# A multi-layer transformer block on one core: the experts' phase placed in one block and one memory map with the gated linear attention

### What does this kernel compute?

```python
# x: 4 x 1024 tokens of 256 floats; four layers, each x + layernorm(layer(layernorm(x)))
x = x + ln(attention(ln(x)))             # 16 heads
x = x + ln(ffn(ln(x)))                   # ternary weights, gelu
# layer 3, gated linear attention (GLA): 16 heads of 64
s_t = exp(g_t) * s_(t-1) + k_t^T v_t;  o_t = q_t s_t        # g: log decay
x = x + ln((rms_norm(o) * sigmoid(ln(x) @ Wog.T)) @ Wo.T)
# layer 4, experts: 8 routed (top 2) and one shared, hidden size 128
scores = sigmoid(x @ gate_W) * route_scale
topk_scores, topk_idx = top_k(scores, 2)
gates = onehot(topk_idx) * topk_scores / topk_scores.sum(-1)
h = gelu(x @ W1[e] + b1[e]);  y = h @ W2[e] + b2[e]         # x is ln(x) here
x = x + ln(sum_e gates[e] * y[e] + gelu(x @ Ws1 + bs1) @ Ws2 + bs2)
```

### What was edited?

The experts' phase has no block of its own any more. `experts_programs` returns pieces that the GLA's engine programs call, and its tiles lie in areas of the GLA's map that are free by then, with the PSUM banks and most semaphores of the phases before counted on from their last values. In the GLA's last supertile, slot 1 normalises and turns the experts' first supertile; slot 2 makes its logits and its routing and the hidden weights' high part; slot 3 turns the gates, sends them through DRAM, makes the hidden weights' low part and runs the first three hidden units. The output weights are split behind the last chunk. The state update of the last chunk of all is left out, since nothing reads it. The GLA's last statistics, normalisation and residual stand between the units of the experts' first supertile. The routing's sigmoid is written as 0.5 + 0.5 tanh(x / 2). Some semaphores of the GLA are merged.

```diff
-    with ExitStack() as ctx:
-        m = Place(nc, ctx, "moe")
...
-        block = ctx.enter_context(nc.Block())
...
+    queries_w, gates_w, values_w = area("f", pt_at, 32 * kb), area("g", pt_at + 33 * kb, 4 * kb), area("h", stacks.q_at, 16 * kb)
...
+    psT, psG = psM[:, 1, 0:ST], psM[:, 1, ST:2 * ST]
+    psH = psM[:, 0, :].rearrange("p (b t) -> p b t", b=2)
+    psY = psSO[:, :, :].rearrange("p (i b) (n c) -> p i (b n) c", i=2, c=D)
...
+        def load_first():
+
+            sp.wait_ge(done.xo_ready, NST - 1)
+            sp.wait_ge(done.x_outd, 16)
             load(0)
-            sp.dma_start(ident[:, :], ident_d).then_inc(ident_in, 16)
-            for k in range(KD):
-                sp.dma_start(wa[:, k, 0:NE, :], w1[:, k * P:(k + 1) * P, :].rearrange("e p h -> p e h")).then_inc(w_in[0], 16)
-            sp.dma_start(wa[:, :, NE, :], ws1.rearrange("(k p) h -> p k h", p=P)).then_inc(w_in[0], 16)
+            sp.wait_ge(done.z_done, NST)
             sp.dma_start(wg[:, :, :], gate_w.rearrange("(k p) e -> p k e", p=P)).then_inc(const_in, 16)
             sp.dma_start(r_scale[:, :], route_scale.to_broadcast([P, 1])).then_inc(const_in, 16)
             sp.dma_start(b_h[:, 0:NE], b1_cols).then_inc(const_in, 16)
             sp.dma_start(b_h[:, NE:NE + 1], bs1_col).then_inc(const_in, 16)
-            sp.wait_ge(b_set, 1)
+
+        def load_hidden():
+            sp.wait_ge(done.og_done, J * NST)
+            for k in range(KD):
+                sp.dma_start(wa[:, k, 0:NE, :], w1[:, k * P:(k + 1) * P, :].rearrange("e p h -> p e h")).then_inc(w_in, 16)
+            sp.dma_start(wa[:, :, NE, :], ws1.rearrange("(k p) h -> p k h", p=P)).then_inc(w_in, 16)
+
+        def load_outputs():
+
+            sp.wait_ge(done.g_done, 2 * CHUNKS)
+            sp.wait_ge(done.k_done, 2 * CHUNKS)
+            sp.wait_ge(done.v_done, 2 * CHUNKS)
+            sp.wait_ge(w_in, W_HIDDEN)
+            sp.dma_start(wb[:, 0:NE, :], w2.rearrange("e h d -> h e d")).then_inc(w_in, 16)
+            sp.dma_start(wb[:, NE, :], ws2).then_inc(w_in, 16)
+            sp.wait_ge(const_set, NE + 2)
+            sp.wait_ge(const_in, N_CONST_A)
             for at in (G_HI, G_LO, G_HI2):
                 sp.dma_start(b_e[at:at + NE, :], b2).then_inc(const_in, 16)
             sp.dma_start(b_s[:, :], row(bs2)).then_inc(const_in, 16)
+
+        def first_gates():
+            sp.wait_ge(done.a_done, 2 * CHUNKS)
             load(1)
-            sp.dma_start(wb[:, 0:NE, :], w2.rearrange("e h d -> h e d")).then_inc(w_in[1], 16)
-            sp.dma_start(wb[:, NE, :], ws2).then_inc(w_in[1], 16)
+            load(2)
             gates_out(0)
...
+        def first_norm():
+
+            dve.wait_ge(done.rows_out, done.ROWS_OUT * NST)
+            dve.wait_ge(done.cols_done, NST)
             normalize_x(0)
+
+        def first_route():
+            dve.wait_ge(done.q_done, J * NST)
+            nc.vector.memset(gparts[:, :, :].bitcast(F32), 0.0).then_inc(const_set, 1)
+            dve.wait_ge(const_in, N_CONST_A)
+            dve.wait_ge(const_set, NE + 1)
+            route_tokens(0)
+
+        def clear_bias():
+            dve.wait_ge(done.v_done, 2 * CHUNKS)
+            nc.vector.memset(b_e[:, :], 0.0).then_inc(const_set, 1)
+
+        def low_hidden():
             low(0, wa, wa_hi, wa_lo)
+        def low_outputs():
+            dve.wait_ge(hi_ready, 2)
+            nc.vector.tensor_tensor(b_parts[G_HI2:GP, :], b_e[G_HI2:GP, :], b_parts[G_HI2:GP, :],
+                                    ALU.subtract).then_inc(lo_ready, 1)
             low(1, wb, wb_hi, wb_lo)
...
+                    if i == 0 and k == 3:
+                        last_stats()
+                    if i == 0 and k == 5:
+                        last_norm()
...
+            if c > 1:
+                pe.wait_ge(*gelu_ready.at(c - 1))
+            else:
+                pe.wait_ge(done.v_ready, 2 * CHUNKS)
+                pe.wait_ge(lo_ready, 1)
...
-                nc.scalar.activation(sig[:, :, :], psG[:, 0:NT * NE].rearrange("p (n e) -> p n e", e=NE),
-                                     ACT.Sigmoid).then_inc(sig_ready, 1)
+            nc.scalar.activation(sig[:, :, :], of_gates(i)[:, 0:NT * NE].rearrange("p (n e) -> p n e", e=NE),
+                                 ACT.Tanh, scale=0.5).then_inc(sig_ready.sem, 1)
...
+        def first_units():
+            act.wait_ge(const_in, N_CONST_A)
+            act.wait_ge(done.o_done, 2 * (CHUNKS - 1))
+            act.wait_ge(done.k_done, 2 * CHUNKS)
             for k in range(2):
                 gelu(0, k)
-            take_gates(0)
-
+
+        def high_outputs():
+            act.wait_ge(const_in, N_CONST_A + N_CONST_B)
+            nc.scalar.copy(b_parts[:, :], b_e[:, :]).then_inc(hi_ready, 1)
+            high_weights(1, wb, wb_hi)
...
+                else:
+                    expert_first()
+            if n == 2 and not last:
+                sp.wait_ge(turned, KD * (i + 2))
+                sp.dma_start(xin[:, :, :], xv[i]).then_inc(x_in, 16)
+            if n == 2 and last:
+                expert_hidden()
+            if n == 3 and last:
+                expert_outputs()
+                sp.wait_ge(kg_ready, 2 * NC * NST)
+                sp.dma_start(x_last[:, :, :], xv[i]).then_inc(x_in, 16)
+                expert_gates()
...
                 if turning and jp % 2:
-                    turn_in(i + 1, jp // 2)
+                    if i + 1 < NST:
+                        turn_in(i + 1, jp // 2)
+                    else:
+                        expert_turn(jp // 2)
...
             scores(0)
             from_state()
-            if n == 2 and not last:
-                decay_inputs(i + 1, 1 - u)
+            if n == 2:
+                if last:
+                    expert_logits()
+                else:
+                    decay_inputs(i + 1, 1 - u)
             if ahead:
                 gate(*nxt, 0)
                 key(*nxt, 0)
-            update()
+                update()
             if n % 2:
                 out_project(c - 1)
             scores(1)
@@ -2264,14 +2481,18 @@
                 gate(*nxt, 1)
                 key(*nxt, 1)
                 keys_turned(nxt[0], nxt[2], 0)
+            if not ahead:
+                expert_gates()
             for g in range(2):
                 from_chunk(g)
+            if not ahead:
+                expert_hidden()
             if ahead:
                 keys_turned(nxt[0], nxt[2], 1)
                 for h in range(2):
                     values(*nxt, h)
             if n % 2 and ahead:
-                half_supertile(nxt[0], nxt[1], nxt[2] // 2, c, n == 1 and not last)
+                half_supertile(nxt[0], nxt[1], nxt[2] // 2, c, n == 1)
...
+            if n == 2 and last:
+                expert_high_hidden()
+            if not ahead:
+                expert_units()
+                expert_high_outputs()
...
-            update()
+            if ahead:
+                update()
+            else:
+                expert_clear()
             weighted(1)
+            if n == 0 and last:
+                expert_set()
+            if not ahead:
+                expert_low_hidden()
...
-            if n == 1 and not last:
-                stats_of_x(i + 1, 1 - u)
+            if n == 1:
+                if last:
+                    expert_stats()
+                else:
+                    stats_of_x(i + 1, 1 - u)
...
+            if n == 1:
+                if last:
+                    expert_norm()
+                else:
+                    normalize_x(i + 1, 1 - u)
+            if n == 2:
+                if last:
+                    expert_route()
+                else:
+                    decays(i + 1)
...
+            expert_low_outputs()
             mean_square(NC * NST - 1)
+            expert_second()
...
+                    if i == 0 and k == 4:
+                        last_root()
+                    if i == 0 and k == 6:
+                        last_residual()
...
-    phase_experts(nc, x3, gate_w, moe_w1, moe_b1_cols, moe_w2, moe_b2, ws1, bs1_col, ws2, bs2, route_scale,
-                  ident, gate_rows, out)
```

More of the change, by code:

```diff
@@ new lines, in vector, with tensor, turn_in, logits @@
+        return (set_constants, first_stats, first_norm, first_turned, first_route, clear_bias, low_hidden, low_outputs,
+                second_norm, rest)
+    def tensor(pe):
+        def turn_in(i, k):
+            if k == 0:
+                pe.wait_ge(*xn_ready.at(NT * (i + 1)))
+            if i == 0:
+                if k == 0:
+                    pe.wait_ge(done.kt_ready, 2 * (CHUNKS - 1))
+                else:
+                    pe.wait_ge(*xlo_ready.at(k))
+            elif k == 0:
+                pe.wait_ge(*xlo_ready.at(KD * i))
+                pe.wait_ge(gT_ready, 1)
+            else:
+                pe.wait_ge(gT_ready, i)
+                pe.wait_ge(done.y_ready, CHUNKS)
+            turn(nc, xn, psX[k] if i else psT, ident, k).then_inc(turned.sem, 1)
```

(67 more changed lines are left out.)

772 lines of the change are left out of this document (405 added, 367 removed).

### Where does the old version spend its time?

The page is one execution under the profiler, slowest core; times in us unless marked ns, Lnnn a source line. Parts: engine busy times, 40 slices in busy tenths (PEclk is TensorE's granted clock), DMA queues, the critical chain, the costliest instruction groups (busy, mean ns, idle before and its releaser), DMA issues. The chain is left out here.

```text
span 2072.0 us, 42700 instructions
## 1 busy us (share of the span) xinstructions
PE 1976.6 (95%) x17170; PEld 1402.5 (68%) x17170; DVE 1616.1 (78%) x2538; ACT 1287.9 (62%) x2569; POOL 621.9 (30%) x480
## 2 busy tenths in 40 slices
PE   7999999999999999998999999999999999389997
PEld 6743333333333347987888888888888888378996
DVE  7789999999999988896667676767676765467774
ACT  3248888888888877776554544445454544156563
POOL 2200000000000014553334343434343434125444
PEclk9979999999999999999999999999999999689999
DMA  6832222223223222316212122212121212222231
GB/s 226 255 61 64 56 77 63 72 56 84 61 65 82 64 76 77 125 41 174 73 63 93 63 93 64 92 64 93 64 92 64 93 63 82 77 107 88 98 113 72
DMA packets 103493, 180.70 MB, mean 87 GB/s; under 512 B 24232, under 2 KB 65856, under 8 KB 98176
## 3 DMA queue, kind: packets, MB, share of 16 engines
q1 hardware_dynamic: 103296, 177.97, 28.1%
HBM read 138.48 MB, written 38.67 MB: 85 GB/s over the span
## 5 line engine op out<-in xcount | busy, mean ns | idle before, releaser
L741 DVE TENSOR_REDUCE att_sb_mx<-att_ps_psM 128x1 f32<-128x1024 f32 x512 | 623.9, 1220 | 27.9 <-PE att_ps_psM L980 24.9
L1194 ACT ACTIVATE att_sb_pt<-att_ps_psSO 128x512 f32<-128x512 f32 x1024 | 556.8, 597 | 94.8 <-PE att_ps_psSO L998 39.9
L980 PE MATMUL att_ps_psM<-stack_sb_k,stack_sb_q 48*128 48x512 f32 x1024 | 382.4, 455 | 4.9 <-DVE att_sb_mx L741 3.3
L998 PE MATMUL att_ps_psSO<-stack_sb_q,stack_sb_k 50*128 50x512 f32 x1024 | 373.6, 444 | 0.0
L1010 PE MATMUL att_ps_psSO<-att_sb_pt,stack_sb_v 128*32 128x256 f32 x4096 | 326.4, 391 | 8.6 <-ACT att_sb_osb L1187 8.6
L998 PEld LDWEIGHTS att_ps_psSO<-stack_sb_q,stack_sb_k 50*128 50x128 f32 x1024 | 153.1, 185 | 201.8 <-ACT att_sb_pt L1194 155.5
L1010 PEld LDWEIGHTS att_ps_psSO<-att_sb_pt,stack_sb_v 128*32 128x32 f32 x4096 | 82.0, 108 | 192.1 <-issue 102.5
L2707 POOL TENSOR_TENSOR glan_sb_dm<-glan_sb_dm,glaa_sb_masked 128x1024 f32<-128x1024 f32 x64 | 173.1, 2725 | 30.3 <-DMA glan_sb_dm<-decay_rows 30.3
L2326 ACT ACTIVATE glag_sb_sg<-att_ps_psM 128x512 f32<-128x512 f32 x64 | 38.3, 598 | 224.6 <-PE att_ps_psM L2085 224.5
L980 PEld LDWEIGHTS att_ps_psM<-stack_sb_k,stack_sb_q 48*128 48x128 f32 x1024 | 157.2, 190 | 19.2 <-DVE att_sb_mx L741 16.2
L2343 ACT ACTIVATE glan_sb_dm<-glan_sb_dm,glaa_sb_neg_g 128x128 f32<-128x128 f32 x512 | 156.5, 392 | 0.2
(11 more groups left out here) (338 smaller groups left out, 5130.1 us busy)
## 6 DMA issues: line engine op xcount, KB each, us to landing
glan_sb_dm<-decay_rows SPq DMA_DIRECT2D x32, 1024.0 KB, 5.3
qk_parts<-stack_sb_part SPq DMA_DIRECT2D x32, 512.0 KB, 3.3
glai_sb_eg<-decay_exp SPq DMA_DIRECT2D x64, 256.0 KB, 6.2
moe_sb_gb<-gate_rows SPq DMA_DIRECT2D x8, 2048.0 KB, 7.9
stack_sb_q<-qk_parts SPq DMA_DIRECT2D x192, 64.0 KB, 2.9
stack_sb_k<-qk_parts SPq DMA_DIRECT2D x96, 128.0 KB, 4.4
att_sb_rb<-sums SPq DMA_DIRECT2D x32, 256.0 KB
attended<-att_sb_on SPq DMA_DIRECT2D x32, 256.0 KB, 4.8
```

The lines of the kernel that those rows point to most:

```text
L741: nc.vector.tensor_reduce(mx[:, qh, 8 * r + c:8 * r + c + 1], psM[:, t % 2, :], AX.X, ALU.max).then_inc(maxima_taken, 1)
L980: mm = pe.matmul(psM[:, t % 2, c * ST:(c + 1) * ST], q[rs, g, qh, j, n * P:(n + 1) * P], k[rs, g, j, c * ST:(c + 1) * ST], start=True, sto ...
L998: pe.matmul(psS[:, ring_slot(pos), :], k[rs, g, j, s * P:(s + 1) * P], q[rs, g, qh, j, :], start=True, stop=True).then_inc(ring_done, 1)
L1194: nc.scalar.activation(pt[:, s % (LAG + 2), ORDER[i], :], psS[:, (pos + 1) % 3, :], ACT.Exp, scale=AD ** -0.5).then_inc(ring_taken, 1)
```

### What were the times without the change?

| | before |
|---|---|
| time, median of 3 runs | 2073.71 us (2072.26 to 2074.11) |
| the profiled execution | 2073.82 us, span 2072.0 us |
| granted TensorE clock, mean | 0.976 |
| busy, PE / DVE / ACT / POOL | 95% / 78% / 62% / 30% |
| instructions | 42700 |

### What did the forecast say?

The serial chain at the GLA-experts seam was taken to bound the start, TensorE everything after it. 34 us sooner start, 2 for gates, 1 to 2 for tanh, less about 1 gave about 37 net: 2037 us, range 2026 to 2046.

### Faster or slower?

The edit saved 1.3% of the run time.

| | before | after |
|---|---|---|
| time, median of 4 runs | 2072.99 us (2070.23 to 2074.11) | 2045.06 us (2044.70 to 2049.59) |
| ratio | | 0.9872, 95% interval 0.9861 to 0.9884 |
| the profiled execution | 2073.82 us, span 2072.0 us | 2044.70 us, span 2042.8 us |
| granted TensorE clock, mean | 0.976 | 0.983 |

The kernel became faster by 26 to 28 us. By the ratio it takes 0.9872 x 2073.71 = 2047.2 us, where 2037 was forecast with 2046 as the upper bound: the direction was right, and 8 us (by the medians, just inside the range) to 10 (by the ratio, just outside it) of the gain did not come.

What follows compares the result with a forecast made beforehand.

Steps and rivals of the forecast that it cites:

- the seam's chain: Between GLA and experts: last chunk, residual, store, barrier, loads and first normalisation each wait in turn; TensorE idles 22.4 us.
- The start: First expert's output matmul on TensorE: forecast near 1796 instead of 1830.3 us, 34 us sooner.
- the turns and logits in earlier slots: Experts' preparation placed beside earlier GLA chunks: estimated to delay the last chunk by 3 us.
- clears and routing: On VectorE's chain at the GLA's last chunk: routing (4.3 us) with its clears adds 5 us.
- The rest of the last chunk to its split output: End of the GLA's last chunk: takes about 9 us, which gives 1785.
- the second input's normalisation and turn: After the second weight subtraction ends near 1789: about 7 us, putting the first output matmul near 1796.
- the GLA's last statistics, normalisation and residual take about 1 us back: GLA remainder run inside the first experts' supertile: costs about 1 us of the gain.
- What counts is how much earlier that output matmul comes: From the first expert's output matmul on, TensorE is the limit (98.8 of 100 us busy); its 34 us lead counts.
- The gates' early landing: First gates land at about 1792, before the first output matmul, saving 2 us more of the wait behind it.
- tanh in place of the sigmoid: Routing in the experts: ScalarE's table loads of 1.28 us mostly go, but TensorE hides them; gain 1 to 2 us.
- The rival, decay rows held back by the experts' loads: Loads and waits on the one DMA queue stretch the GLA's last four chunks: about 2080 us; slower given 0.02.

### Why the direction was right and the size too large

**The main cause of the gain: the seam's chain was cut, as forecast.** Before, TensorE stood idle 22.39 us between the GLA and the experts. With one block, early loads and the rest of the change, but the experts' preparation still behind the last chunk, the first expert's output matmuls came 22 us sooner after a fixed point in the GLA, and the kernel took 2061.2 us against 2073.0 before. With the preparation beside the last chunks as well they came 30.5 us sooner, and it took 2045.1. Both halves of the change are worth about 13 to 14 us of the time.

**The start was forecast 34 us sooner and came 30.5 sooner.** The larger terms held: the turns and logits in earlier slots delayed the last chunk by 3.5 us (forecast 3), and clears and routing took 5.0 us (from 1768.5 to 1773.5, forecast 5). The rest of the last chunk to its split output was forecast to end at 1785 and ended at 1787.2. Nearly all of that is one wait that the forecast left out, 1.99 us of VectorE. The sum treated VectorE's list of work as if it were never short of input, but routing was put ahead of the weighting of the first half of the scores, and TensorE computes the second half only when the first is weighted; so TensorE idled 3.19 us behind routing, and VectorE idled in turn. With routing moved between the two halves that wait is gone and the first output matmul comes 2.1 us sooner. The rest is the second input's normalisation and turn: 8.1 us instead of about 7.

**The step that failed most is "the GLA's last statistics, normalisation and residual take about 1 us back": they take 6.1.** The forecast gave no working for that 1 us: it left out what these instructions run beside. Without them the stretch from the sixth to the ninth expert unit takes 11.1 us, with them 17.2. The residual alone accounts for 4.5 of it. It is one GpSimd instruction of 2.41 us, and VectorE's gate multiplication that starts 0.11 us behind it takes 2.84 us instead of 0.68. Then three engines that take their work in order pass the delay on: ScalarE's copy waits for the multiplication, the gates' copy waits behind that copy, and TensorE waits 3.53 us for the gates' copy in the middle of the third supertile's turn, where it waits 1.41 with the residual left out and not at all with the whole remainder left out. So 3.5 of the 6.1 us are this wait; most of the rest, 2.4 us, is TensorE's clock, which fell from the upper to the lower of its levels, 2.4 to 1.2 GHz, after the wait (0.70 and 0.62 granted over the ten us around it). In the profiled execution of the kernel with sigmoid put back the same wait, 3.55 us, came with the clock at 1.00, and the stretch took 14.8 us, 2.4 less. Without the waits, TensorE's work there took 13.7 us in the changed kernel and 11.1 to 11.3 wherever the clock stayed at 1.00. Done a few us later, while VectorE waits for the next gates, the same instructions cost nothing that can be seen: 11.1 us in that stretch, and 2041.5 us in all, beside 2045.2.

By the Trainium skill, page "SBUF — State Buffer", section "Who interferes with whom", a VectorE instruction with two SBUF inputs contends with a GpSimd instruction that reads SBUF. Of the ports that the two engines share the same section says, of VectorE's two-port modes, "Whoever issues first gets the shared pair for the whole instruction", while the other engine is blocked fully. Carried over to VectorE's two SBUF inputs, an instruction that starts just behind the residual should wait about for its end and then take its own time. The trace agrees: both inputs are SBUF tiles, and the multiplication ends 0.54 us after the residual, where alone it takes 0.68.

**"What counts is how much earlier that output matmul comes" was the wrong marker.** It takes for granted that TensorE is the limit from the first output matmul on. That holds in the steady part (98.96 of 100 us busy), but not in the first experts' supertile, where TensorE still waited 3.53 us for the copy of the next gates. The test was direct: with the second input's normalisation and turn moved behind the first gate multiplications the first output matmul came 6.6 us sooner, the next five units took 5.0 us longer, and the time was 2044.6 us. What counts is where the last long wait of TensorE ends, here at the third supertile's turn: in that kernel it ended 1.6 us sooner, and the end came 1.3 us sooner.

**The gates' early landing was right**: VectorE's wait of 5.00 us for the first gates is gone, and 1.5 us came out of the next stretch, forecast 2.

**No gain of tanh in place of the sigmoid is seen, forecast 1 to 2 us.** With sigmoid back 15 more table loads of 1.283 us each ran in the experts; the 60 units behind the first supertile took 190.9 us, where two executions with tanh took 190.8 and 192.7, and the kernel 2044.0 us instead of 2045.1. The forecast had said itself that TensorE hides these loads, and should have put down 0.

**The rival, decay rows held back by the experts' loads, did not happen**: the chunk before the last was delayed by the 3.5 us above, and in the last 100 us of the GLA no engine waited for a DMA, where before GpSimd had waited once, 1.7 us, for decay rows.

**The sum.** Forecast 34 + 2 + 1.5 - 1 = 36.5. The trace: 30.5 sooner at the start, 1.5 for the gates, 0 for tanh, 6.1 back for the remainder. Besides, 1.3 us in the stretch from the sixth to the ninth unit (12.4 before, 11.1 without the remainder) and 2.8 us in the steady part came free, and the end behind the last units grew by 1.1: 30.5 + 1.5 - 6.1 + 1.3 + 2.8 - 1.1 = 28.9, as measured. The last three were not forecast, and by luck they made the miss 3.0 us smaller. The 2.8 are not tanh's, as they stay with sigmoid, and they are not a gain to count on: in a second profiled execution of the changed kernel they were 0.9, and the whole came to 26.4. No run was made on them.

**What a better version gains.** With the remainder later and routing between the halves the kernel took 2037.8 us, 0.9830 (0.9815 to 0.9845) of the time before; with the second input's turn later and sigmoid besides, 2035.1 us, 0.9816 (0.9803 to 0.9829). Both are below the changed kernel's 2045.1, and the first is within 1 us of the forecast's time, reached by two moves that the forecast did not have.

### What carries over to other kernels?

When a seam is closed, the first stretch behind it is not yet the steady state: follow the limiting engine through all of its waits up to the point from which it is never idle, and measure to there, not to its first instruction. Work pushed out of a chain must be given a place by what runs beside it; the same residual cost 4.5 us beside a gate multiplication and nothing that can be seen beside a wait for a DMA. And before work is put into a slot of an engine, ask who feeds that engine's next instruction and whether that feeder waits for the engine.

### What did the runs show of the hardware that was not expected?

- A GpSimd addition of 128x1024 floats (2.41 us) held up a VectorE multiplication of 128x512 floats with both inputs in SBUF that started 0.11 us behind it: 2.84 us instead of 0.68. In a second execution two such multiplications took 3.44 us again, and 1.28 with the addition elsewhere.
- After an idle time of 3.3 to 3.8 us at the same place TensorE's granted clock fell in five profiled executions out of six, to between 0.50 and 0.66 in the lowest window of 5 us, and stayed at 1.00 in one. Between two of them, alike but for the routing's sigmoid, it made 2.4 us. What decides it stays open.
- The end behind the last units takes 18.2 us in every kernel with one block and 17.1 before, with the same work in it. From VectorE's last operation to the end of the span it was 5.2 us instead of 4.1. No run was made on this, and it stays open.
